# Issuing weight loads from ScalarE's queue in the first two blocks of each sequence

**Profiler page.** The page is one execution under the profiler, slowest core; times in us unless marked ns, Lnnn a source line. Parts: engine busy times, 40 slices in busy tenths (PEclk is TensorE's granted clock), DMA queues, the critical chain, the costliest instruction groups (busy, mean ns, idle before and its releaser), DMA issues.

```text
span 1830.2 us, 31202 instructions; the slowest of 8 cores (1795.3 to 1830.2 us)
## 1 busy us (share of the span) xinstructions
PE 1376.4 (75%) x9088; PEld 658.6 (36%) x9088; DVE 1098.6 (60%) x1609; ACT 798.1 (44%) x1504; POOL 631.3 (34%) x643
## 2 busy tenths in 40 slices
PE   3646797796878767777778998898778776766665
PEld 1223243343433344333334344343333343333332
DVE  4332366457755687667785366556755686766663
ACT  0112323452446444566454333364336544565641
POOL 8124642562243512423221662545234421200111
PEclk8768899898999998899889999899889999988877
DMA  9999799999999999999987987999999999998995
GB/s 159 163 176 158 152 173 168 251 172 173 203 266 183 179 188 193 239 200 181 193 180 167 234 159 174 229 221 182 205 208 217 192 193 190 234 186 161 176 169 115
DMA packets 698882, 346.04 MB, mean 189 GB/s; under 512 B 618832, under 2 KB 655712, under 8 KB 698720
## 3 DMA queue, kind: packets, MB, share of 16 engines
q1 hardware_dynamic: 657792, 295.81, 82.2%
q0 software_dynamic: 40928, 48.25, 18.3%
HBM read 182.46 MB, written 31.46 MB: 117 GB/s over the span
## 4 chain that ended last, share of the span: by engine, by line
SPq 28%; PE 27%; DMA 13%; issue 12%; DVE 12%; ACT 5%; POOL 2%; DVEq 0%; ACTq 0%; POOLq 0%
SPq L391 18%; PE ps L636 17%; DMA pt<-pbuf 5%; DMA rr<-rb 4%; PE ps L689 4%; DMA swp<-swp 3%; SPq L373 3%; DVE nm L806 3%; SPq L398 3%; DVE nm L801 3%; SPq L355 2%; PE ps L712 2%; PE ps L634 1%; DVE ps L811 1%; ACT pbuf L886 1%
## 5 line engine op out<-in xcount | busy, mean ns | idle before, releaser
L882 ACT ACTIVATE pbuf<-ps,nm 128x128 bf16<-128x128 f32 (+11 forms) x384 | 365.9, 953 | 709.1 <-DVE nm L801 660.7
L801 DVE TENSOR_REDUCE nm<-ps 128x1 f32<-128x128 f32 (+11 forms) x384 | 390.0, 1019 | 285.0 <-PE ps L694 238.8
L689 PE MATMUL ps<-ktil,qdup 64*128 64x512 bf16 (+3 forms) x1280 | 260.0, 367 | 171.6 <-ACT pbuf L886 109.7
L493 POOL CAST rb<-rec 128x256 bf16<-128x256 f32 x128 | 66.0, 515 | 776.7 <-DVE rec L825 776.7
L636 PE MATMUL ps<-xr,wbuf 128*128 128x512 bf16 x1024 | 270.6, 412 | 30.4 <-ACT rt L898 12.0
L712 PE MATMUL ps<-pt,vtok 128*64 128x256 bf16 (+1 forms) x2304 | 181.6, 288 | 99.6 <-DMA pt<-pbuf 90.6
L636 PE MATMUL ps<-xn,wbuf 128*128 128x512 bf16 x768 | 209.3, 421 | 59.4 <-DVE ktil L767 36.3
L886 ACT ACTIVATE pbuf<-ps,nm 128x1024 bf16<-128x1024 f32 x128 | 142.5, 1113 | 223.6 <-DVE ps L811 201.4
L689 PEld LDWEIGHTS ps<-ktil,qdup 64*128 64x128 bf16 x1280 | 67.3, 94 | 398.7 <-issue 396.4
L806 DVE TENSOR_REDUCE nm<-ps 128x1 f32<-128x1024 f32 x128 | 156.2, 1220 | 57.6 <-PE ps L689 57.4
L811 DVE TENSOR_SCALAR_CACHE_REDUCE ps<-ps,nm 128x640 f32<-128x640 f32 (+3 forms) x128 | 139.8, 1093 | 53.0 <-PE ps L689 22.6
(11 more groups left out here) (62 smaller groups left out, 1732.5 us busy)
## 6 DMA issues: line engine op xcount, KB each, us to landing
wbuf<-wtmp SPq DMA_DIRECT2D x220, 512.0 KB, 4.9
swp<-swp SPq DMA_DIRECT2D x128, 128.0 KB, 3.9
y<-rt POOLq DMA_DIRECT2D x32, 512.0 KB, 5.7
wtmp<-wall POOLq DMA_DIRECT2D x24, 512.0 KB, 29.8
xn<-x POOLq DMA_DIRECT2D x32, 256.0 KB, 8.4
pt<-pbuf SPq DMA_TRANSPOSE x512, 4.8
rt<-x POOLq DMA_DIRECT2D x32, 256.0 KB, 8.6
qdup<-qdup SPq DMA_DIRECT2D x48, 128.0 KB, 4.7
```

What stands on the lines that cost most here:

```text
L689: mm = e.matmul(ps[:, co:co + N], qd4[r:r + 64, h // 2, chn % 2, 128 * t:128 * t + 128], kt4[r:r + 64, h // 2, chn, 0:N], start=True, stop ...
L801: e.tensor_reduce(out=nm[:, u:u + 1], in_=ps[:, co:co + kext], axis=AX.X, op=OP.max, negate=True).then_inc(v_max, 1)
L882: e.activation(P[:, 0:kext], ps[:, co:co + kext], AF.Exp, bias=nm[:, u:u + 1], scale=1.0, accum_out=l0[:, u:u + 1]).then_inc(a_exp, 1)
```

**Old kernel.**

| what | value |
|---|---|
| time, median of 3 runs | 1837.58 us (1826.85 to 1838.54) |
| profiled execution, time | 1831.98 us |
| profiled execution, span of its slowest core | 1830.2 us |
| busy: PE, DVE, ACT, POOL | 75%, 60%, 44%, 34% |
| chain that ended last: SyncE's queue, PE, DMA, issue, DVE, ACT | 28%, 27%, 13%, 12%, 12%, 5% |
| its largest lines: SPq L391, PE L636 | 18%, 17% |
| weight loads (L355) | 220 of 512 KB, 4.9 us to landing |
| transposes (L391) | 512 records, 4.8 us to landing |

**Reference program.**

```
xn = layernorm(x)                                   # x: 16 x 2048 x 1024, f32
K, Q, V = split(xn @ W_kqv.T)                       # 16 heads of 64, rope on Q and K
attn = softmax(causal(Q K^T / 8)) V @ W_o.T
xr, xk = token shift of xn (mu_r, mu_k)
ffn = sigmoid(xr @ W_r.T) * (square(relu(xk @ W_k.T)) @ W_v.T)
y = x + attn + ffn
```

**Change tried.** ScalarE issues the load when the step in which its buffer comes free lies in a block of position 0 or 1, one step later than SyncE did: after the exponential of the next step and before the dense evacuations there. SyncE keeps the others. `load` is moved out of `sync` and takes the engine.

```diff
+    def load(e, i):
+        n, sl = LOADS[i], i % NSLOT
+        w = w_index(n)
+        if w not in [w_index(m) for m in LOADS[NSLOT:i]]:
+            e.wait_ge(d_cast[w], 16)
+        if i < 2 * NSLOT:
+            e.wait_ge(d_cast[w_index(LOADS[i - NSLOT])], 16)
+        e.wait_ge(p_d, LAST_OF[i - NSLOT] + 1)
+        if i >= 2 * NSLOT:
+            e.wait_ge(d_w[sl], w_val(i - NSLOT))
+        e.dma_start(out=wbuf[sl][:], in_=wtmp_h[w]).then_inc(d_w[sl], 16)
+
+    def by_act(i):
+        return 0 <= STEP[LAST_OF[i - NSLOT]] < 64 * NBLK and STEP[LAST_OF[i - NSLOT]] // 64 % NJ < 2
...
     def sync(e):
...
             for i in range(NSLOT, len(LOADS)):
-                if STEP[LAST_OF[i - NSLOT]] == g:
-                    load(i)
+                if STEP[LAST_OF[i - NSLOT]] == g and not by_act(i):
+                    load(e, i)
...
     def scalar(e):
...
             if g < 64 * NBLK:
                 soft(b, st)
+            for i in range(NSLOT, len(LOADS)):
+                if STEP[LAST_OF[i - NSLOT]] == g - 1 and by_act(i):
+                    load(e, i)
             for n in EVAC_AT[g]:
```

More of the change, by code:

```diff
@@ L343, in keep @@
             e.dma_start(out=wtmp_h[w], in_=wbuf[i][:]).then_inc(d_cast[w], 16)
[L345 to L355, removed]
         def maps(b):
@@ L403, in sync @@
             keep(i)
-        load(NSLOT)
-        load(NSLOT + 1)
+        load(e, NSLOT)
+        load(e, NSLOT + 1)
         swap(0, 0)
-        load(NSLOT + 2)
+        load(e, NSLOT + 2)
         for g in range(END):
```

**Forecast.** In each sequence's first two blocks the chain of waits was taken to run mostly through SyncE's queue, with TensorE's dense matmuls sharing it. 1837.6 - 21 + 5 = 1821.6 us, said as 1819 for a little more gain; range 1793 to 1843.

**Effect.** Run time went up by 2.4%.

The changed kernel takes 1873.49 us (median of 4 runs, 1870.98 to 1887.64) beside 1835.69 us for the kernel before (4 runs): a ratio of 1.0242, 95% interval 1.0202 to 1.0282. It is slower by 38 us, where 1819 us, in a range of 1793 to 1843, had been forecast.

The account below looks back on a forecast made before the run.

Parts of the forecast that it names:

- 25.8 us of SyncE's share in the chain of waits for weight loads: SyncE's queue, first two blocks of each sequence: weight loads (L355) hold 3.6 + 5.8 + 8.8 + 7.6 us of four 180 us windows.
- moving them frees 21 us: SyncE's chain: of 26 us freed, TensorE's own work takes over some; counted at 0.8, 21 us are gained.
- a little more gain: SyncE's queue: transposes no longer wait behind 512 KB loads that take 4.8 us to land, so 1819 instead of 1821.6 us.
- about 5 us for its issues: ScalarE's loop of score, maximum and exponential: about one load in ten at full price, 11 x 0.47 = 5 us added.
- issuing a load one step later costs nothing: Weight slots: refilled three pairs of groups before use, while a load lands in 4.8 us, 9.5 at most; no cost.
- Its way to a slower kernel: ScalarE's issues held up at 1.3 us each, a third on the exponential loop: 49 us added, 1861 us; slower over 1%: 0.15.

**Why the prediction was wrong.**

The main cause of the outcome: weight loads in a queue of their own, beside software DMAs (those that GpSimd issues), hold up the transposes that TensorE waits for. TensorE's waits for them grew from 15.5 to 29.8 us in each second block of a sequence (mean of the eight cores). It happens at two places of these blocks, after step 10, where loads of x for the layer norm and stores of y are in flight, and after steps 44 and 46, beside the accumulating loads of x. The two blocks took 17.0 and 16.4 us longer, out of 48.3 us by which the mean span of the cores grew in the profiled executions (the kernel's time, which goes by the slowest core, grew by 38 us).

Two runs show the place: with the 30 loads issued around those software DMAs put back on SyncE and 84 left on ScalarE, the kernel took 1.0052 (1.0028 to 1.0075) of the time before; with the 26 other loads of the same blocks put back instead, 1.0257 (1.0193 to 1.0322). A third shows that GpSimd's DMAs are needed for the stalls after steps 44 and 46: with the accumulating loads of x cut to one partition these steps took 3.0 and 3.3 us instead of 11.4 and 11.5, and the step after 10, whose software DMAs stayed, took 15.4 us. For the stall after step 10 the part of the software DMAs is argued from this likeness and not shown.

Point by point:

- The prediction took 25.8 us of SyncE's share in the chain of waits for weight loads, and held that moving them frees 21 us. This step failed. The share left the chain, and the time did not. Where the added stalls are small the gain was at most a few us: the first block of the first sequence took 221.7 us instead of 223.6. With all 114 loads cut to one partition the kernel took 1760.36 us when SyncE issued them and 1758.04 us when ScalarE did (one run each), so without traffic the issue was worth 2 us or nothing, while the traffic of the same loads was worth 68 us. The reading that fits both is that SyncE's queue stood in the chain because its transposes were held up by busy DMA engines, so that taking away one of its issues gained little. The table of slices of the page before had the DMA engines at 9 tenths nearly throughout; that row should have been read beside the chain.
- It expected a little more gain, since the transposes no longer queue behind 512 KB loads. This was wrong in sign. The order within one queue had kept the three kinds of traffic from meeting for long: in the second blocks 14.9 us per core before and 54.5 us after, with transposing packets of 29 and 79 ns. The Trainium skill (DMA: Bandwidth & Descriptors, Issuing engines are not separate DMA queues) says that DMAs of all issuing engines interleave on the same 16 DMA engines and that starting them from several saves only the sequencer's issue time. The runs agree that there is no gain in bandwidth, and show a loss of 2.4% beside it.
- It charged ScalarE about 5 us for its issues. No run shows such a cost: the issues took 0.327 us (median) and 0.391 us at most, ScalarE's queue had 0% of the chain, and the steps between exponentials in the second blocks had a lower median than before (2.43 and 2.42 us against 2.47 and 2.57).
- It held that issuing a load one step later costs nothing. This was right: with all loads on SyncE and the 114 a step late the ratio was 1.0015 (0.9991 to 1.0040). In the changed kernel, where a load took up to 24.9 us to land, TensorE's waits on core 4 in the first two blocks of the second sequence name no weight load either.
- Its way to a slower kernel was that issues on ScalarE are held up when the DMA engines are full, for 1861 us. The time was near by chance, the mechanism was another. No issue on ScalarE was held up; those that grew long were SyncE's transposes, up to 13.5 us.

What stays open: why the DMA engines move only 97 GB/s in all during such a stall, where they moved 213 GB/s from the same step on before. The records show longer transposing packets, not what they wait for. Whether it matters that GpSimd issues the third kind, or only that there is more traffic, no run has separated. Nor is it enough that the three kinds of traffic meet: in the first blocks they met for 77.1 us per core in the changed kernel, with packets of 32 ns. Also open is the first block of the second sequence, which lost 9.5 us in steps of 6 to 10 us: it took 4.2 us longer with the delay alone, and no run put its loads back apart. With the 30 loads put back it was still 9.6 us longer than before.

**What to carry to other kernels.**

When an engine that issues DMAs heads the chain of waits, first look whether its issues are long because the DMA engines are full. Here less traffic then helped (68 us), and moving issues to another engine did not. One queue is also an order: here, loads that followed transposes in it met them and the software DMAs for 14.9 us per core in the two second blocks, and for 54.5 us from a queue of their own. If loads are to be moved all the same, try first to keep them off the stretches in which software DMAs are in flight beside transposes: in this kernel that brought the loss from 2.4% down to 0.5%, though no gain.

**What the runs showed of the hardware.**

- With transposes (SyncE's queue), 4 KB packets (ScalarE's queue) and accumulating software DMAs in flight together the throughput of one core fell to 97 GB/s over 34 us, at 84.8% busy for the transposes' queue. Between 1100 and 1340 us a transpose took up to 30.9 us to land on that core.
- With the loads on ScalarE's queue kept away from the software DMAs in the second blocks, the longest landing there was 11.3 us, and 12.7 us in the kernel before.
- The three kinds together do not always slow each other: in the first blocks of the sequences a transposing packet took 32 ns while all three were at work, in the second blocks 79 ns.
- TensorE's granted clock fell at such places in both kernels. At step 10 of block 5 (core 4) it was 1.00 in the 12 us before TensorE waited 14.7 us for a transpose, and 0.53, near its lower level, in the 4.6 us behind the wait; in the kernel before, behind a step of 9.1 us at the same place, it was 0.58.
- The issue of a 512 KB load took 0.327 us on ScalarE and 0.472 us on SyncE (medians).
